# Masks and row maxima in the contraction of head pairs, with queries and keys placed by DMAs, in a two-layer block on eight cores

### What does this kernel compute?

```python
qkv = hidden_states @ c_attn_w + c_attn_b            # 16 heads, d = 8
k_str = every fourth key (strided), k_loc = the 64 keys of the query's own block
fmask = 0 where the key is not later than the query, -10000 elsewhere
w = einsum('bhnqd,bhnkd->bhnqk', fq, [k_str, k_loc]) * scale + fmask
w = softmax(w); out = einsum(w, [v_str, v_loc]) @ c_proj_w + c_proj_b
```

### What does the change do?

- Queries and keys of all 16 heads are projected once, 8 rows a head ("G" steps, four pieces), split, stored to DRAM in three copies and read back into the places where two heads share the 64 rows of a contraction. Heads 0 to 3 have also pieces of the old form ("K", three), for the first six strips.
- Rows 24 to 31 and 56 to 127 of the contraction hold tables for masks and maxima: block masks, and a query's place in its block against a key's. These tables are made once by GpSimd and ScalarE and copied by DMAs. The mask matmul of the local S steps and the bias of the exp go.
- VectorE takes the maxima of two heads in one reduction, without a mask. The first six strips add their mask by two matmuls of 384 columns each.
- An A step has two matmuls in place of three; the maxima go by a copy into eight rows of the query tile, in place of a sum over all 128.
- Filler matmuls beside early strips are gone. The early projection piece of the last expert comes after `down` of expert 6, the pieces in the gap around LN2 are others, and ScalarE loads the exp table ahead of them.

```diff
-FAR = -1.0e38
+FAR = -2.0 ** 126
...
-KW = 2 * NG + P
+KW = 3 * P
...
+BLK, QB = 64, OWN // 64
+BLOCK_AT, PLACE_AT = 24, (56, 64)
+MAX_ROWS = slice(64, 64 + 2 * GH)
+STRIPS = 6
...
-EARLY_STEPS = [("K", 0, 0), ("K", 0, 1)]
-GAP_STEPS = [("V", 0, 0), ("K", 1, 0), ("K", 1, 1), ("K", 2, 0), ("K", 3, 0), ("Y", 0, 0)]
+EARLY_STEPS = [("K", 0, 0)]
+GAP_STEPS = [("V", 0, 0), ("K", 0, 1), ("G", 0, 0), ("G", 0, 1), ("Y", 0, 0)]
 
 
 def late_steps():
-    steps = [("K", 0, 2), ("K", 1, 2), ("A", 0, 0), ("A", 0, 1), ("V", 0, 1), ("A", 0, 2), ("K", 0, 3), ("A", 0, 3),
-             ("K", 1, 3), ("K", 2, 1), ("N", 0, 0), ("A", 1, 0), ("M", 0, 0), ("K", 2, 3), ("A", 1, 1), ("K", 2, 2)]
-    ends = [("K", 3, 1), ("K", 3, 2), ("K", 3, 3), ("Y", 0, 1)]
+    steps = [("K", 0, 2), ("G", 0, 3), ("A", 0, 0), ("A", 0, 1), ("V", 0, 1), ("A", 0, 2), ("G", 0, 2), ("A", 0, 3),
+             ("N", 0, 0), ("A", 1, 0), ("M", 0, 0), ("A", 1, 1)]
...
+        q_held = nc.dram_tensor("q_held", (3 * P, OWN), F32R, kind="Internal").ap().bitcast(F32)
+        k_held = nc.dram_tensor("k_held", (3 * P, KC), F32R, kind="Internal").ap().bitcast(F32)
+        t_held = nc.dram_tensor("t_held", (P, GH * KC), F32R, kind="Internal").ap().bitcast(F32)
...
+        def copy_of(held, t):
+
+            return held.rearrange("(h t e) n -> t h e n", h=NH, t=3)[t]
+
+        def tokens_out(eng, c):
+
+            part = slice(0, MID) if c == 0 else slice(MID, OWN)
+            for t in range(3):
+                eng.dma_start(copy_of(q_held, t)[:, :, part], qa[:, t // 2, part].bitcast(F32)).then_inc(q_out[c], 16)
...
+            sp.wait_ge(qtab_ready, 1)
+            sp.dma_start(qp[:, 1:NP, :].bitcast(F32),
+                         qp[:, 0:1, :].bitcast(F32).broadcast_to([P, NP - 1, OWN])).then_inc(q_table, 16)
+            sp.wait_ge(kz_ready, GH)
+            sp.dma_start(t_held, kz[0].rearrange("p r c -> p (r c)").bitcast(F32)).then_inc(t_out, 16)
+            sp.wait_ge(t_out, 16)
             sp.wait_ge(h_ps, 2 * E + 2 * KE)
-            sp.dma_start(kz[1].bitcast(F32), kz0[:, :, :].bitcast(F32)).then_inc(kz_copied, 16)
-            sp.wait_ge(kz_copied, 16)
-            wk.run(layer1, EARLY_STEPS)
-            sp.dma_start(kz[2].bitcast(F32), kz[1].bitcast(F32)).then_inc(kz_copied, 16)
-            sp.wait_ge(kz_copied, 2 * 16)
-            wk.run(layer1, GAP_STEPS + STEPS)
+            sp.dma_start(kz[1].rearrange("p r c -> p (r c)").bitcast(F32), t_held).then_inc(k_table[1], 16)
+
+            def rows_of(held):
+
+                return held.rearrange("(j s x) n -> s x j n", s=2, x=KQ)
+
+            def pairs_in(lo, hi, done):
+                for s in range(2):
+                    sp.dma_start(qp[32 * s:32 * s + KQ, lo:hi, :].bitcast(F32),
+                                 rows_of(q_held)[s][:, lo:hi, :]).then_inc(done, 16)
+
+            def keys_in(g):
+                for s in range(2):
+                    rows = kz[g % KZ][32 * s:32 * s + KQ, :, :].rearrange("p (j s) n -> p s j n", s=2)[:, s, :, :]
+                    sp.dma_start(rows.bitcast(F32), rows_of(k_held)[s][:, 2 * g:2 * g + 2, :]).then_inc(k_rows[g], 16)
+
+            sp.wait_ge(split_ready, SPLIT[0])
+            tokens_out(sp, 0)
+            sp.wait_ge(qk_ready, 2)
+            sp.wait_ge(k0_ready, 2)
+            for r in range(GH):
+                sp.dma_start(kz[0][32 * (r % 2):32 * (r % 2) + KQ, r, :].bitcast(F32),
+                             k0[32 * r:32 * r + KQ, :].bitcast(F32)).then_inc(k_rows[0], 16)
+            sp.wait_ge(q_table, 16)
+            for c in range(2):
+                sp.wait_ge(q_out[c], 3 * 16)
+            pairs_in(0, 2, q_rows[0])
+            sp.wait_ge(split_ready, SPLIT[2])
+            for t in range(3):
+                sp.dma_start(copy_of(k_held, t)[GH:, :, :], ka[32:, t % 2, :].bitcast(F32)).then_inc(k_out, 16)
+            pairs_in(2, 4, q_rows[1])
+            sp.wait_ge(k_table[1], 16)
+            sp.wait_ge(k_out, 3 * 16)
+            keys_in(1)
+            pairs_in(4, NP, q_rows[2])
+            sp.dma_start(kz[2].rearrange("p r c -> p (r c)").bitcast(F32), t_held).then_inc(k_table[2], 16)
+            sp.wait_ge(k_table[2], 16)
+            keys_in(2)
+            sp.wait_ge(s_ps, PAIRS * SETS)
+            keys_in(3)
...
+                elif kind == "G":
+                    misc_full(act, wk)
+                    side, lo, hi = EVERY[i]
+                    n, k = hi - lo, "QK".index(side)
+                    if i in (1, 2):
+                        act.wait_ge(qk_ready, i)
+                    o, to = bank[wk.misc()][:, 0:n], (qa, ka)[k]
+                    scale, bias = (SCALE, 1.0)[k], (bqs[:, 1:2], bplain[:, 1:2])[k]
+                    S.activation(to[:, 0, lo:hi], o, ACT.Identity, scale=scale, bias=bias)
+                    S.activation(full[FULL_SLOT[wk.step]][:, 0:n], o, ACT.Identity, scale=scale,
+                                 bias=bias).then_inc(m_used[wk.misc()], 1)
...
-                    S.activation(pT[:, n % 8, :], bank[score_bank(n)[0]], ACT.Exp,
-                                 bias=e_["otherm"] if PARTS[i // 2] == "other" else 0.0).then_inc(p_ready, 1)
+                    S.activation(pT[:, n % 8, :], bank[score_bank(n)[0]], ACT.Exp).then_inc(p_ready, 1)
...
+                    if c == 1 and e < GH:
+                        if e == 0:
+                            act.wait_ge(ktab_ready, 1)
+                        S.activation(kz[0][:, e, :], ktab, ACT.Identity, scale=rowmul[:, :],
+                                     bias=rowadd[:, e:e + 1]).then_inc(kz_ready, 1)
...
+            wk.run(layer1, [("G", 0, 3), ("G", 0, 1), ("V", 0, 1)])
+            act.wait_ge(split_ready, SPLIT[3])
+            tokens_out(act, 1)
+            wk.run(layer1, [("G", 0, 2)])
+            wk.run(layer1, [step for step in STEPS if step[0] not in "KGV"])
...
+            def keys_table():
+
+                link(G_.memset(ktab, 0.0))
+                link(select(ktab[0:32, 0:OWN], ALU.is_equal, FAR, -BLOCK_AT, 1, [[-1, QB], [0, BLK]]))
                 pool.wait_ge(early_in, 16)
-                G_.tensor_copy(pick[:, 28:28 + NO], ident[:, 0:NO])
-                G_.tensor_copy(pick[:, 60:60 + NO], ident[:, NO:2 * NO])
-                link(G_.affine_select(out=rank[:, :], in_=rank[:, :], compare_op=ALU.is_ge, fill=MASK,
-                                      base=0, pattern=[[-1, 2 * NO], [0, NG // (2 * NO)]], channel_multiplier=1))
-                link(G_.affine_select(out=rank[:, :], in_=rank[:, :], compare_op=ALU.not_equal, fill=FAR,
-                                      base=0, pattern=[[-1, 2 * NO], [0, NG // (2 * NO)]], channel_multiplier=1))
-                pool.sem_inc(rank_ready, 1)
-                link(G_.affine_select(out=mloc[:, :], in_=mloc[:, :], compare_op=ALU.is_ge, fill=MASK,
-                                      base=0, pattern=[[1, P]], channel_multiplier=-1))
+                link(G_.tensor_tensor(ktab[0:32, OWN:TOK], ones[0:32, 0:P], e_["otherm"][0:32, :].broadcast_to([32, P]),
+                                      ALU.mult))
+                far = ktab[0:32, TOK:KC]
+                link(select(far, ALU.is_ge, MASK, -BLOCK_AT, 1, [[-1, QB], [0, NG // QB]]))
+                link(select(far, ALU.not_equal, FAR, -BLOCK_AT, 1, [[-1, QB], [0, NG // QB]]))
+                places(ktab, ALU.is_ge, MASK)
+                pool.sem_inc(ktab_ready, 1)
+
+            def tokens_table():
+
+                first = qp[:, 0, :]
+                link(G_.memset(first.bitcast(F32), 0.0))
+                link(select(first[0:32, :], ALU.not_equal, 1.0, -BLOCK_AT, 1, [[-1, QB], [0, BLK]]))
+                places(first, ALU.not_equal, 1.0)
+                link(G_.memset(first[MAX_ROWS, :].bitcast(F32), 0.0))
+                pool.sem_inc(qtab_ready, 1)
...
-                        V.tensor_tensor_reduce(junk[:, 2 * (n % 2) + m, :].rearrange("p (k n) -> p k n", k=3), mine,
-                                               mask1[:, tile, :].rearrange("p (k n) -> p k n", k=3),
-                                               1.0, -3.0e38, ALU.add, ALU.max,
-                                               mx[:, g % 2, i // 2, r:r + 1]).then_inc(a_used, 1)
+                    lo, best = AB[n % 2][0], mx[:, g % 2, i // 2, 2 * (i % 2):2 * (i % 2) + 2]
+                    if n < STRIPS:
+                        V.tensor_reduce(best, banks[:, lo:lo + 2, 0:KW], AX.X, ALU.max).then_inc(a_used, 1)
+                    else:
+                        scores = banks[:, lo:lo + 2, :].rearrange("p b n -> p (b n)")[:, 0:3 * PW]
+                        V.tensor_reduce(best, scores.rearrange("p (k r n) -> p r k n", k=3, r=2),
+                                        AX.XY, ALU.max).then_inc(a_used, 1)
...
-                    V.tensor_tensor(qm[:, g % 2, :], bank[wk.misc()][:, 0:PW],
-                                    qs[:, g // PAIRS, pair(g % PAIRS)].bitcast(F32), ALU.add).then_inc(qm_ready, 1)
```

(119 more changed lines are left out.)

257 lines of the change are left out of this document (112 added, 145 removed).

### What does the profiler show before the change?

How to read it: one execution, slowest core, us unless ns; L and a number is a source line. 1 busy time by engine, 2 the same in 40 slices (tenths; PEclk the granted TensorE clock), 3 DMA queues, 4 the chain that set the end, 5 groups by cost and what they waited for, 6 DMA issues and landing times.

```text
span 145.1 us, 3162 instructions; the slowest of 8 cores (143.6 to 145.1 us)
## 1 busy us (share of the span) xinstructions
PE 133.8 (92%) x1108; PEld 116.0 (80%) x1108; DVE 97.2 (67%) x343; ACT 85.0 (59%) x182; POOL 46.8 (32%) x79
## 2 busy tenths in 40 slices
PE   5987999999999999999999978999989898989982
PEld 4745998988999999999996667877787877768741
DVE  0577989896556677777554889768685969594032
ACT  4116787474526473236987766768676565647840
POOL 8451361683478902000545755041110110000000
PEclk9999999999999999999999999999999999999997
DMA  4799991000000000039590330300210000000002
GB/s 84 197 306 301 292 366 45 0 0 2 5 0 2 0 0 5 0 108 318 160 287 0 88 88 5 88 0 2 55 38 0 2 5 0 0 5 0 0 5 72
DMA packets 3683, 10.63 MB, mean 73 GB/s; under 512 B 682, under 2 KB 1460, under 8 KB 3284
## 3 DMA queue, kind: packets, MB, share of 16 engines
q1 hardware_dynamic: 3504, 10.41, 24.5%
q10 hardware_dynamic: 164, 0.02, 0.1%
HBM read 5.75 MB, written 0.26 MB: 41 GB/s over the span
## 4 chain that ended last, share of the span: by engine, by line
PE 61%; DVE 21%; DMA 4%; issue 4%; ACT 3%; POOL 3%; SPq 1%; DVEq 0%; ACTq 0%
PE banks L1049 59%; DVE junk L976 6%; DMA x_tok<-x_dram 4%; DVE actT L887 2%; POOL ln L612 1%; DVE stats L769 1%; DVE gt L816 1%; DVE zs L826 1%; DVE x_tok L872 1%; PE banks L1273 1%; POOL zl L639 1%; POOL qs L726 1%; DVE carry L834 1%; DVE moments L748 0%; DVE nm L986 0%
## 5 line engine op out<-in xcount | busy, mean ns | idle before, releaser
L976 DVE CUSTOM_DVE_ANT_0 junk<-banks,mask 128x384 f32<-128x384 f32 x64 | 31.7, 553 | 4.0 <-PE banks L1049 4.0
L531 ACT ACTIVATE sil<-banks,pack 128x384 f32<-128x384 f32 (+1 forms) x32 | 16.7, 527 | 21.6 <-PE banks L1049 21.5
L1049 PE MATMUL banks<-xh,W1s 128*128 128x384 f32 (+1 forms) x128 | 25.6, 321 | 0.3 <-DVE actT L887 0.2
L448 ACT ACTIVATE experts<-banks 128x512 f32<-128x512 f32 x32 | 18.3, 599 | 10.3 <-PE banks L1049 10.1
L887 DVE SCALAR_TENSOR_TENSOR actT<-banks,pack,sil 128x384 f32<-128x384 f32 (+1 forms) x32 | 17.3, 548 | 7.1 <-ACT sil L531 6.7
L1049 PEld LDWEIGHTS banks<-xh,W1s 128*128 128x128 f32 x128 | 19.5, 190 | 1.2 <-ACT xh L411 0.5
L1049 PE MATMUL banks<-experts,actT 128*128 128x128 f32 x160 | 20.4, 276 | 0.0
L1049 PEld LDWEIGHTS banks<-experts,actT 128*128 128x128 f32 x160 | 19.4, 191 | 0.2 <-issue 0.2
L1049 PE MATMUL banks<-xl,W1s 128*128 128x384 f32 (+1 forms) x64 | 14.7, 311 | 0.6 <-DVE xl L781 0.6
L872 DVE SCALAR_TENSOR_TENSOR x_tok<-banks,w,x_tok 128x128 f32<-128x128 f32 x40 | 11.8, 345 | 4.5 <-PE banks L1049 3.8
L616 POOL TENSOR_TENSOR W1s<-experts,W1s 128x512 fp32r<-128x512 f32 x7 | 9.1, 1305 | 13.9 <-ACT W1s L403 12.2
(11 more groups left out here) (222 smaller groups left out, 250.0 us busy)
## 6 DMA issues: line engine op xcount, KB each, us to landing
experts<-experts_dram SPq DMA_DIRECT2D x7, 384.0 KB, 12.2
W1s<-kz SPq DMA_DIRECT2D x1, 1536.0 KB, 7.0
W1s<-W1s SPq DMA_DIRECT2D x1, 1536.0 KB, 7.3
pack<-pack_dram SPq DMA_DIRECT2D x1, 1028.0 KB, 15.0
kz<-ks SPq DMA_DIRECT2D x8, 78.0 KB
W1s<-ks SPq DMA_DIRECT2D x8, 78.0 KB
pack<-pack_dram SPq DMA_DIRECT2D x1, 578.5 KB, 8.5
x_tok<-x_dram SPq DMA_DIRECT2D x1, 320.0 KB, 6.3
```

Of the source, the lines that this page charges most:

```text
L448: S.activation(pT[:, n % 8, :], bank[score_bank(n)[0]], ACT.Exp, bias=e_["otherm"] if PARTS[i // 2] == "other" else 0.0).then_inc(p_ready, 1)
L531: S.activation(sil[:, u % 2, 0:n], bank[2 * (u % 2)][:, 0:n], ACT.Silu, bias=b1[:, j, e:e + 1]).then_inc(sil_ready, 1)
L976: V.tensor_tensor_reduce(junk[:, 2 * (n % 2) + m, :].rearrange("p (k n) -> p k n", k=3), mine, mask1[:, tile, :].rearrange("p (k n) -> p k ...
L1049: return pe.matmul(o, l, r_, start=first, stop=last, **k)
```

### What were the times without the change?

| | |
|---|---|
| time, median of 3 runs | 147.41 us |
| the profiled execution, slowest core | span 145.1 us |
| spans of the eight cores | 143.6 to 145.1 us |
| TensorE busy | 133.8 us (92%) |
| VectorE busy | 97.2 us (67%) |
| ScalarE busy | 85.0 us (59%) |
| GpSimd busy | 46.8 us (32%) |
| granted TensorE clock, mean | 0.993 |

### Did it help?

The edit cost 2.2% of the run time.

| | before | after |
|---|---|---|
| time, median | 147.54 us (4 runs, 146.99 to 151.62) | 151.56 us (4 runs, 149.41 to 153.08) |
| ratio | 1 | 1.0218, 95% interval 1.0134 to 1.0301 |
| spans of the eight cores in the profiled run | 143.6 to 145.1 us | 146.9 to 151.4 us |
| granted clock, by core | 0.993 to 1.000 | 0.910 to 0.951 |
| VectorE, ScalarE, GpSimd busy (slowest core) | 97.2, 85.0, 46.8 us | 97.7, 78.4, 39.5 us |

What follows compares the result with a forecast made beforehand. TensorE was taken to set the pace in the second layer's steady part. Gains of 3.3, 1.3 and 2 us, put at 6.5 together, less waits of 1 and 1 to 2 us, left 4.2: 147.4 to 143.2 us, range 138.5 to 148.0.

Steps and rivals of the forecast that it cites:

- The gain in the steady units: Second layer, steady part: period falls from 6.95 to about 6.3 us, giving 3.3 us, and units 0, 6, 7 1.3 more.
- The reduction: A strip's row maxima on VectorE: one reduction of 768 elements, 0.9 us against 0.98 for two passes, worth 0.2 us a unit.
- the keys' round trip: Keys of heads 4 to 7 to DRAM and back, wanted before unit 0 ends: some 6 us, wait of 1 to 2 us.
- the rival: Keys' trip some 10 us, TensorE idle 5 to 7 us before units 0 and 2, clock falls: 149 us; slower by over 2% 0.15.
- The 2 us hoped for around LN2 and the first strips: LN2 stretch and first strip to maxima of unit 0 (5.7 us) may shrink by 2 us, as projection pieces and fillers go.
- The wait of 1 us for the first query pairs: Last query piece, sent after ScalarE copies the second values, is wanted at the seventh strip: a wait of 1 us.
- The sum: Whole kernel: gains together 6.5 us, less waits of 1 us and 1 to 2 us, leave 4.2 us.

### Why was the prediction wrong?

The kernel was forecast 2.9% faster (143.2 us) and is 2.2% slower (151.56 us after 147.54). The main cause is the keys' trip through DRAM. (A unit is four heads by two tiles; its strips are the score matmuls whose row maxima VectorE takes.) The strips of unit 2 need keys that are split at 85 to 86 us, stored to DRAM, loaded back and used 9.7 to 14.2 us later, while TensorE stands idle for 2.4 to 5.9 us and stays at 1.2 GHz, to which its clock had fallen before. With the queries and keys of heads 4 to 15 read from a tensor that was filled long before, those of heads 4 to 7 ahead of the attention, the kernel took 146.12 us, 0.5% faster than before; the maxima of units 1 and 2 were then 6.6 us apart in place of 11.0 (5.8 before the change). That is 4.0 of the 7.4 us between the forecast ratio (0.971) and the measured one (1.0218). With the eight removed fillers put back as well it is 5.4 us (ratio 0.9851).

Point by point:

- **The gain in the steady units was right in mechanism and nearly in size.** Forecast: a period of 6.3 us in place of 6.95, without two mask matmuls of 512 columns and with one reduction in place of two passes. Measured: 6.33 us on the slowest core, and 2.65 us less from unit 3 to unit 7. The forecast summed 4.6 us over all units; unit 3 to the end gave 3.3 us, and units 0 to 2 gave nothing because they waited. With the keys early and the clock held they gave 0.4 us each from unit 1 to unit 3 (5.39 us after 5.81, 6.54 after 6.96). The reduction came out as estimated, at 0.9 us: it keeps VectorE busy for 0.89 us a strip in place of 0.98.
- **The step that failed is the size of the keys' round trip and of the wait for it.** The trip was taken as 6 us and the wait as 1 to 2 us, between rows of 1.6 us for small stores and 7 us for large copies. Measured on the slowest core: three strided stores issued one after the other at 0.78 us each, 6.25 us (4.5 to 6.7 by core) to land 0.86 MB, then 4.15 us (2.9 to 5.4) for the load, 12.5 us in all and 4.2 us of idle TensorE. The profiled run was a long one; with the eight fillers put back and the trip untouched it was 9.7 to 11.0 us, with 3.2 to 4.2 us of idle TensorE. At full clock, with fillers in every wait, the keys came 1.9 to 3.4 us after TensorE was ready for them. By the Trainium skill (DMA: Bandwidth & Descriptors, "Anatomy of one DMA", a fit for DMAs that GpSimd issues) a DMA has some 2 us of fixed cost, mostly the receipt of its last write, plus bytes over 436 GB/s; for the 0.86 MB as one store that would be an estimate of 4 us. The trace has 4.5 to 6.7 us, for three stores issued by SyncE. For the 64 KB query stores the same rule gives an estimate of 2.15 us, and it agrees: they landed in 2.0 us.
- **The clock was left out of the sum and named only in the rival.** That rival, a trip of 10 us, idle TensorE, a falling clock and 149 us, had the trip right, and the time passed it by 2.6 us. It had the order of the clock wrong: on all eight cores the clock had fallen (80.1 to 88.3 us) before the wait for the keys began (92.6 to 94.4 us), and the wait kept it low until 100.7 to 107.7 us, against 95.0 to 97.1 us with the keys read early. Fillers in every wait kept it at 1.00 and brought the ratio from 1.0218 to 1.0137, with 1.3 us of their own overrun inside it, so no run prices the clock alone. The removed fillers alone brought nothing (1.0226). Without the keys' wait they were worth something (0.9946 to 0.9851, intervals that just touch), so clock and wait aren't two independent sums.
- **The 2 us hoped for around LN2 and the first strips did not come.** The first strip started at 78.44 us in the mean, 78.56 before, and the maxima of unit 0 came 5.9 us later even where the clock held (5.7 before). Three reasons show in the traces. The removed fillers had stood in a wait that is still there: TensorE is now idle for 0.76 us ahead of the first strip, until VectorE has split the first keys, and with the fillers put back the first strip starts only 0.1 us later. The early strips got two mask matmuls each. And GpSimd now splits a projected piece while VectorE normalises the last two tiles: these took 0.71 and 1.03 us instead of 0.34, and with GpSimd held back they took 0.34 again, though the first strip then came only 0.27 us sooner. The Trainium skill (GPSIMD Engine Reference, "Key points") says that GpSimd shares its SBUF interfaces with VectorE and collides with its two-port modes and two-input instructions. The trace agrees that the two collide; it does not show by which of these.
- **The wait of 1 us for the first query pairs was right.** On three cores TensorE was idle for 0.6 to 0.9 us for them, behind 0.5 to 1.1 us of idle time for the row maxima of unit 0, and on the others half-clock strips left no such wait.
- **The sum was loose.** The gains add to 6.6 us, not 6.5, and less 1 us and 1 to 2 us they leave 3.6 to 4.6 us, of which 4.2 was taken. This changed nothing in the outcome.

What stays open: how much the change would give with no trip at all. The run meant to show it delayed the query stores behind a table load and ended level with before (0.9995). The best seen is 0.9851, with early keys and the eight fillers; the one core on which the clock then never fell needed 140.5 us after 143.6. How the loss divides between the wait and the clock is open too.

### What carries over to other kernels?

A trip through DRAM inside a phase is store issue + landing + load issue + landing, in series, on one queue's order: sum all four for the real pattern and bytes, and start from when the last piece is ready, not the first. An idle stretch of TensorE can be charged twice, by itself and by the half clock that follows or lasts longer for it, so a kernel with a tight static order can pay for a late transfer beyond its wait. Fillers that are to hold the clock in a wait must end before the awaited data is there; the longer ones here became the wait themselves. When a queue is reordered to bring one transfer forward, look at what then stands behind it.

### What did the runs show of the hardware?

- VectorE's tensor_scalar on 128x128 fp32 went from 0.34 us to 0.71 and 1.03 us beside two-input splits on GpSimd, and back to 0.34 us once these waited, on every core.
- A strided store of 288 KB occupied its issuing queue for 0.78 us, against 0.3 to 0.4 us for the loads of 96 to 144 KB, so three of them delayed what followed by 2.4 us.
- The clock fell at different moments on cores that run the same program: at 80 us on four cores and 85 to 88 us on the others. The spans of that run go from 146.9 to 151.4 us; with the clock held by fillers they lie within 145.4 to 146.6 us. The keys' trip, 9.7 to 14.2 us by core, spreads them too.
- One max reduction over 768 fp32 numbers from two PSUM banks took 0.95 us, little less than two fused add-and-max passes over 384 numbers each (0.98 us).
